# Another order of the same instructions in the first phase, on all five engines

### What does this kernel compute?

```python
def _L0_ffn_ref(x, phi_w, phi_b, expert_w, expert_b):   # x: 8192 tokens x 128 here, after a layer norm
    n, p = 64, 32                                        # experts, slots
    logits = (jnp.einsum('tzd,ed->tze', x, phi_w) + phi_b).reshape(t, z, n, p)
    D = jax.nn.softmax(logits, axis=3)
    C = jax.nn.softmax(logits, axis=2)
    X_tilde = jnp.einsum('tznp,tzd->npd', D, x)
    ...
    Y_tilde = jnp.einsum('npd,ndH->npH', X_tilde, expert_w) + expert_b[:, None, :]
    Y = jnp.einsum('tznp,npH->tzH', C, Y_tilde)
    return Y

xn = _layernorm(x, axis=-1)
s = _L0_attn_ref(xn, L0_attn_Wq, L0_attn_bq)
g = _silu(_L0_ffn_ref(xn, ...))
x = x + s * g
... # a second layer: a gated recurrence, and a feed-forward part
```

### Which lines change?

The loop bodies of `sync1`, `tensor1`, `scalar1`, `vector1` and `gpsimd1`, and GpSimd's written-out last round, list the same calls in another order. No call is added or taken away, and the waits inside the calls, the tiles and the number of buffers stay as they are.

```diff
--- before.py
+++ after.py
@@ -484,14 +484,14 @@
                 for i in range(-3, UNITS // TPB + 3):
                     rows(i - 2, 3)
                     exps_stored(i - 2, 2)
+                    exps_stored(i - 1, 0)
                     exps_stored(i - 2, 3)
-                    exps_stored(i - 1, 0)
                     rows(i - 1, 2)
                     rows_stored(i - 2)
                     rows(i - 1, 1)
                     loaded(i)
+                    exps_stored(i - 1, 1)
                     rows(i, 0)
-                    exps_stored(i - 1, 1)
 
                 for g in range(EARLY):
                     load_experts(e, g, EWA[:, g * EG:(g + 1) * EG, :])
@@ -574,8 +574,8 @@
                                  skip_group_check=True).then_inc(s_xa)
 
                 for i in range(-3, UNITS // TPB + 3):
+                    shift_experts(i - 2, 2, 1)
                     logits(i - 2, 3, 1)
-                    shift_experts(i - 2, 2, 1)
                     x_tilde(i - 2, 0, 0)
                     shift_slots(i - 2, 2, 0)
                     shift_slots(i - 2, 2, 1)
@@ -587,16 +587,16 @@
                     shift_experts(i - 2, 3, 1)
                     x_tilde(i - 2, 1, 0)
                     shift_slots(i - 2, 3, 0)
+                    shift_slots(i - 2, 3, 1)
                     x_tilde(i - 2, 1, 1)
-                    shift_slots(i - 2, 3, 1)
-                    phi_turned(i - 2)
                     turn_max(i - 1, 0)
                     logits(i - 1, 1, 0)
                     shift_experts(i - 1, 0, 0)
+                    logits(i - 1, 1, 1)
                     shift_experts(i - 1, 0, 1)
-                    logits(i - 1, 1, 1)
                     shift_slots(i - 1, 0, 0)
                     x_tilde(i - 2, 2, 0)
+                    phi_turned(i - 2)
                     shift_slots(i - 1, 0, 1)
                     x_tilde(i - 2, 2, 1)
                     logits(i - 1, 2, 0)
@@ -608,8 +608,8 @@
                     shift_slots(i - 1, 1, 0)
                     tiles_turned(i - 1)
                     shift_slots(i - 1, 1, 1)
+                    x_tilde(i - 2, 3, 1)
                     turn_max(i - 1, 2)
-                    x_tilde(i - 2, 3, 1)
                     logits(i - 1, 3, 0)
                     shift_experts(i - 1, 2, 0)
 
@@ -714,43 +714,43 @@
                     sum_log(i - 2, 0)
                     exp_experts(i - 2, 1, 0)
                     exp_experts(i - 2, 1, 1)
-                    normalised(i - 1, 0)
                     sum_inverse(i - 2, 0)
                     shift_kept(i - 2, 1)
                     exp_slots(i - 2, 1, 0)
                     exp_slots(i - 2, 1, 1)
+                    deviation_log(i)
                     max_copied(i - 2, 2)
+                    deviation_inverse(i)
                     sum_log(i - 2, 1)
                     x_tilde_copied(i - 3, 3)
+                    normalised(i - 1, 0)
                     sum_inverse(i - 2, 1)
                     exp_experts(i - 2, 2, 0)
                     exp_experts(i - 2, 2, 1)
+                    normalised(i - 1, 1)
                     exp_slots(i - 2, 2, 0)
                     exp_slots(i - 2, 2, 1)
+                    tiles_high(i - 2)
+                    max_copied(i - 2, 3)
                     shift_kept(i - 2, 2)
-                    tiles_high(i - 2)
-                    normalised(i - 1, 1)
-                    max_copied(i - 2, 3)
-                    sum_log(i - 2, 2)
-                    deviation_log(i)
-                    sum_inverse(i - 2, 2)
                     exp_experts(i - 2, 3, 0)
                     exp_experts(i - 2, 3, 1)
-                    deviation_inverse(i)
+                    sum_log(i - 2, 2)
+                    sum_inverse(i - 2, 2)
                     exp_slots(i - 2, 3, 0)
-                    normalised(i - 1, 2)
-                    max_copied(i - 1, 0)
                     exp_slots(i - 2, 3, 1)
                     shift_kept(i - 2, 3)
+                    max_copied(i - 1, 0)
+                    normalised(i - 1, 2)
                     exp_experts(i - 1, 0, 0)
+                    exp_experts(i - 1, 0, 1)
+                    exp_slots(i - 1, 0, 0)
                     sum_log(i - 2, 3)
+                    shift_kept(i - 1, 0)
+                    sum_inverse(i - 2, 3)
+                    phi_high(i - 2)
+                    exp_slots(i - 1, 0, 1)
                     normalised(i - 1, 3)
-                    sum_inverse(i - 2, 3)
-                    exp_experts(i - 1, 0, 1)
-                    phi_high(i - 2)
-                    exp_slots(i - 1, 0, 0)
-                    shift_kept(i - 1, 0)
-                    exp_slots(i - 1, 0, 1)
 
             def vector1(e):
                 def statistics(i):
@@ -830,14 +830,15 @@
                         slot_sums_of(e, i)
 
                 for i in range(-3, UNITS // TPB + 3):
-                    moments(i + 1)
                     expert_sum(i - 2, 3)
                     tiles_low(i - 2)
+                    moments(i + 1)
                     minus_mean(i)
                     expert_max(i - 1, 1, 0)
                     expert_max(i - 1, 1, 1)
                     slot_max(i - 1, 1)
                     expert_sum(i - 1, 0)
+                    phi_low(i - 2)
                     expert_max(i - 1, 2, 0)
                     expert_max(i - 1, 2, 1)
                     slot_max(i - 1, 2)
@@ -846,7 +847,6 @@
                     expert_max(i - 1, 3, 0)
                     expert_max(i - 1, 3, 1)
                     slot_max(i - 1, 3)
-                    phi_low(i - 2)
                     expert_sum(i - 1, 2)
                     expert_max(i, 0, 0)
                     expert_max(i, 0, 1)
@@ -880,37 +880,37 @@
                     if v is not None:
                         quarter_sum_of(e, v)
 
+                last = UNITS // TPB - 1
                 for i in range(-3, UNITS // TPB + 1):
+                    dispatch(i - 2, 0, 0)
                     quarter_sum(i - 2, 0)
-                    dispatch(i - 2, 0, 0)
                     dispatch(i - 2, 0, 1)
+                    dispatch(i - 2, 1, 0)
                     half_sum(i - 2, 1)
-                    dispatch(i - 2, 1, 0)
+                    dispatch(i - 2, 1, 1)
                     quarter_sum(i - 2, 1)
-                    dispatch(i - 2, 1, 1)
                     half_sum(i - 2, 2)
+                    quarter_sum(i - 2, 2)
                     dispatch(i - 2, 2, 0)
-                    quarter_sum(i - 2, 2)
                     dispatch(i - 2, 2, 1)
                     half_sum(i - 2, 3)
+                    quarter_sum(i - 2, 3)
                     dispatch(i - 2, 3, 0)
-                    quarter_sum(i - 2, 3)
+                    dispatch(i - 2, 3, 1)
                     half_sum(i - 1, 0)
-                    dispatch(i - 2, 3, 1)
-
-                last = UNITS // TPB - 1
-                quarter_sum(last, 0)
+
                 dispatch(last, 0, 0)
                 dispatch(last, 0, 1)
                 half_sum(last, 1)
                 dispatch(last, 1, 0)
+                quarter_sum(last, 0)
+                dispatch(last, 1, 1)
+                dispatch(last, 2, 0)
                 quarter_sum(last, 1)
-                dispatch(last, 1, 1)
-                half_sum(last, 2)
-                dispatch(last, 2, 0)
                 dispatch(last, 2, 1)
                 dispatch(last, 3, 0)
                 dispatch(last, 3, 1)
+                half_sum(last, 2)
 
             def sync01(e):
                 sync0(e)
```

### What did one profiled run look like?

The page is one execution under the profiler, slowest core; times in us unless marked ns, Lnnn a source line. Parts: engine busy times, 40 slices in busy tenths (PEclk is TensorE's granted clock), DMA queues, the critical chain, the costliest instruction groups (busy, mean ns, idle before and its releaser), DMA issues. The chain is left out here.

```text
span 1179.1 us, 17775 instructions
## 1 busy us (share of the span) xinstructions
PE 1150.5 (98%) x5165; PEld 796.8 (68%) x5165; DVE 1029.6 (87%) x1608; ACT 984.0 (83%) x2128; POOL 964.2 (82%) x770
## 2 busy tenths in 40 slices
PE   7999999999999999999989999999999999999996
PEld 6666666566666666666457777777777777777773
DVE  7999999999999999999766778888877888887877
ACT  5877877777767666667668999999999999999998
POOL 3999999898999999999788878878777878777751
PEclk9999999999999999999999999999999999999999
DMA  4435435434424433443764444344444343444420
GB/s 132 167 137 201 152 130 186 156 123 165 155 110 161 156 125 121 161 156 114 224 206 158 130 141 154 115 135 134 144 138 148 116 151 117 136 144 143 139 76 19
DMA packets 125264, 167.38 MB, mean 142 GB/s; under 512 B 7536, under 2 KB 102000, under 8 KB 125040
## 3 DMA queue, kind: packets, MB, share of 16 engines
q1 hardware_dynamic: 123984, 165.71, 41.4%
q10 hardware_dynamic: 1184, 0.53, 0.2%
HBM read 90.71 MB, written 75.50 MB: 141 GB/s over the span
## 5 line engine op out<-in xcount | busy, mean ns | idle before, releaser
L146 POOL TENSOR_TENSOR exp_slots_loaded<-exp_slots_loaded,slot_max 128x1024 f32<-128x1024 f32 x128 | 330.5, 2599 | 9.9 <-DMA exp_slots_loaded<-exp_slots 9.3
L868 POOL TENSOR_TENSOR dd<-ed,rz 128x512 f32<-128x512 f32 x256 | 267.6, 1051 | 24.4 <-ACT rz L698 23.2
L573 PE MATMUL acc<-dd,xns 128*128 128x512 f32 x512 | 261.1, 592 | 0.7 <-POOL dd L868 0.7
L1927 DVE TENSOR_TENSOR clo<-ct,chi 128x512 fp32r<-128x512 f32 x256 | 170.1, 680 | 31.9 <-ACT chi L1595 30.9
L176 POOL TENSOR_TENSOR ch<-exp_slots_loaded 128x512 f32<-128x512 f32 x128 | 165.9, 1296 | 30.6 <-ACT exp_slots_loaded L676 29.6
L805 DVE TENSOR_REDUCE mr<-lg 128x16 fp32r<-128x512 f32 x256 | 168.2, 686 | 18.3 <-PE lg L514 15.9
L667 ACT ACTIVATE ed<-lg 128x512 f32<-128x512 f32 x256 | 145.7, 594 | 39.7 <-PE lg L550 37.8
L676 ACT ACTIVATE exp_slots_loaded<-lg 128x512 f32<-128x512 f32 x256 | 145.4, 594 | 25.7 <-PE lg L559 23.8
L821 DVE TENSOR_REDUCE zd<-ed 128x32 f32<-128x1024 f32 x128 | 154.7, 1209 | 1.5 <-ACT ed L667 1.5
L814 DVE TENSOR_REDUCE mr<-lg 128x32 fp32r<-128x1024 f32 x128 | 155.6, 1216 | 0.0
L1595 ACT ACTIVATE chi<-ct 128x512 fp32r<-128x512 f32 x256 | 147.5, 597 | 7.5 <-PE ct L1229 5.2
(11 more groups left out here) (317 smaller groups left out, 2506.2 us busy)
## 6 DMA issues: line engine op xcount, KB each, us to landing
exp_slots<-exp_slots_loaded SPq DMA_DIRECT2D x128, 512.0 KB, 3.4
exp_slots_loaded<-exp_slots SPq DMA_DIRECT2D x128, 512.0 KB, 3.5
xns<-xn_rows SPq DMA_DIRECT2D x128, 64.0 KB, 1.9
b_xraw<-in_xT SPq DMA_DIRECT2D x16, 256.0 KB, 3.6
out_t<-b_ti SPq DMA_DIRECT2D x15, 256.0 KB, 2.0
expert_w_late<-in_expert_w SPq DMA_DIRECT2D x5, 512.0 KB, 11.4
xn_rows<-slot_sum SPq DMA_DIRECT2D x8, 256.0 KB, 2.5
expert_w_early<-in_expert_w SPq DMA_DIRECT2D x3, 512.0 KB, 5.8
```

The source lines that it names most:

```text
L146: e.tensor_tensor(rows, rows, joined(SM, b)[:, h].unsqueeze(2).broadcast_to([P, TPB, GC * EPC, NP]), ALU.mult).then_inc(s_we)
L573: e.matmul(acc[k][:, :], xns[v % RX][:, :], dd[v % RX][:, bank(k)], start=tile == 0, stop=tile == NT - 1, skip_group_check=True).then_inc( ...
L868: e.tensor_tensor(dd[v % RX][:, bank(k)].rearrange("q (n p) -> q n p", p=NP), ed[v % RD][:, bank(k)].rearrange("q (n p) -> q n p", p=NP), ...
L1927: e.tensor_tensor(clo[g % RC][:, :], ct[c % 2][:, :], hi_f32(chi[g % RC][:, :]), ALU.subtract).then_inc(c_l)
```

### How fast was the old version?

| | us |
|---|---|
| median of 3 runs | 1180.55 (1180.03 to 1183.29) |
| profiled execution, its own time | 1181.29 |
| span of its profile | 1179.1 |

### What was expected?

Only the limiting engine's idle time could go: at most 6 us on TensorE (second 64 units), 0.5 and 3.3 us on VectorE (first 64), ceiling near 9 us. Under half, about 4 us, gave 1176.5 us, range 1171 to 1184 us.

### Faster or slower?

The kernel needs nearly the same time, 0.39% less.

The changed kernel takes 1176.21 us (median of 5, 1175.69 to 1177.59) against 1181.05 us before (median of 5). The ratio is 0.9961, with a 95% interval of 0.995 to 0.9972: 4.8 us less, 0.4%. The spans of the two profiled executions are 1179.1 and 1174.1 us.

A forecast was written before the change was run, and what follows sets the result against it.

The forecast's parts named there:

- about 4 us of idle time taken out of the first phase: First phase: under half of the ceiling near 9 us is counted on, about 4 us, giving 1176.5 us.
- which place, and that TensorE sets the second half: TensorE: x_tilde(3, 1) goes ahead of unit 2's turn; second 64 units: 4.15 us of work in 4.24 us a unit.
- all 40 waits as waits in front of this one turn: TensorE, turn of unit 2's maxima: weight loads waited there for VectorE 40 times, 11.9 us, only part idle in the array.
- how much the second half gives: TensorE, second 64 units: 0.09 us of idle a unit, at most 6 us in all.
- VectorE keeps its work, so the first stretch can give 0.5 us at most: First 64 units: VectorE busy 129.49 of 130 us, then 126.70; at most 0.5 us and 3.3 us to gain.
- a half_sum behind GpSimd's last dispatch is worth 1 us: GpSimd's last round: a half_sum put behind the last dispatch gains about 1 us at the end of the phase.
- The risk that was named: ScalarE's later inverse for dispatch(2): GpSimd and TensorE wait 0.3 us more in 32 rounds, about 1190 us; slower overall 0.18.
- The ceiling in the prediction: First phase: the most that idle time could give, from TensorE's second and VectorE's first 64 units, near 9 us.

### Why was the prediction right in its time, and where its steps were right and wrong?

Forecast were 1176.5 us, as about 4 us of idle time taken out of the first phase; measured were 1176.21 us, 4.8 us less than before (ratio 0.9961, 0.995 to 0.9972). A round below is four units of 128 tokens, 1024 logits for each; rounds 0 to 15 are the first half of the 128 units, rounds 16 to 31 the second.

**The main cause: two swaps of neighbours.** TensorE turns the maxima of unit 2 behind an x_tilde (the product that adds to `acc`) now, not ahead of it, and GpSimd makes that x_tilde's input ahead of a half_sum. These two alone, made in the kernel before, gave 1176.28 us against 1180.52 (ratio 0.9963, 0.9949 to 0.9977), as much as the whole change. Rounds 16 to 30 went from 16.96 to 16.74 us and rounds 1 to 10 from 17.59 to 17.50 us.

**Right: which place, and that TensorE sets the second half.** The prediction named this swap, and held that only part of the weight loads' 11.9 us of waiting for the maxima was idle time of the array. Before, the turn ended 0.34 us behind the shift in front of it in the mean of rounds 16 to 29, where it needs 0.11; with the swap it needed 0.11. The 0.22 us a round that the swaps gave is that idle time. TensorE counts as 99.9% busy from 380 to 540 us before all the while: the bubble shows in the distance between the ends of matmuls, not in the busy share.

**Misread: all 40 waits as waits in front of this one turn.** Only 18 of them, 6.5 us, were in front of the turn of unit 2; 18 others, 4.5 us, were in front of the turn of unit 0, which took its 0.11 us in rounds 16 to 29 all the same. In the changed kernel the same waits come to 17.1 us and the rounds are shorter, so their sum is no measure of the gain.

**Right in size, but blind to a setback: how much the second half gives.** With all lists changed, rounds 16 to 30 gained 0.08 us each, not the 0.22 of the swaps alone. The trace of the changed kernel has a new delay of 0.12 us in front of the second shift to the slots of unit 3, which now stands ahead of an x_tilde and waits for ScalarE's exponential. That this call's place costs it was not shown alone: putting only it back took 1183.49 us, since ScalarE's new list copies the next maxima behind the exponential that the shift feeds, and the array then lost 0.43 us a round waiting for the copy.

**Wrong: "VectorE keeps its work, so the first stretch can give 0.5 us at most".** From 30 to 160 us VectorE was busy 129.49 of 130 us, yet the rounds there became 0.10 us shorter, about 0.8 us in 7.4 rounds. Its busy time held a wait. The minus_mean (four elements in each of 128 partitions, both inputs in SBUF) ended within 15 to 22 ns of the end of a GpSimd half_sum in rounds 1 to 10 of the kernel before, 0.16 us behind the instruction in front of it; when the half_sum was over before, that took 0.05 to 0.07 us. The obvious other reason, that the moments moved on VectorE's own list, made no difference to these rounds (17.48 us a round with them put back, in one run).

**Missed: the one-time call.** The prediction put nothing on phi_turned, TensorE's turn of the last columns of phi, which acts once in the phase. Before, TensorE stood still 1.15 us for it, VectorE then 1.55 us, and round 14 took 18.77 us; changed, it took 17.30. With the call alone put back it took 18.52 us and the kernel 1178.07 us.

**Wrong: a half_sum behind GpSimd's last dispatch is worth 1 us.** The last round became 0.9 us longer, not shorter. The half_sum was worth nothing there: before, GpSimd still waited 0.24 us for the inverse behind it. With GpSimd's old last round put back the round took 12.61 us in place of 13.30, since in the new list a quarter_sum of 0.7 us stands behind the wait for the inverse. With only ScalarE's logarithm of unit 2 put back ahead of the exponentials it took 12.24 us, as the dispatches then began 1.1 us earlier. Each of the two is one run.

**The risk that was named: a late inverse makes GpSimd wait 0.3 us more in every round, and TensorE with it, to 1190 us.** Its first half came about. GpSimd's waits from 380 to 540 us, before (two rows) and after:

```profile
POOL ch L176 <- ACT exp_slots_loaded L676: 4.4, 9, 0.5
POOL dd L868 <- ACT rz L698: 4.0, 19, 0.2
POOL dd L868 <- ACT rz L698: 7.2, 19, 0.4
```

The waits for the inverse grew by 3.2 us in 9.5 rounds, 0.3 us a round, while those in front of a half_sum went away. TensorE did not wait with it: each product of x_tilde ended its usual 0.43 us behind the one in front of it. Only in the last round, where nothing is left to fill the wait, did it reach TensorE. With the inverse early again the kernel took 1183.16 us, in one run, with rounds of 17.88 and 17.00 us for 17.49 and 16.88.

So the total came out close with luck in it. The ceiling in the prediction is not its own sum either: 5.8, 0.5 and 3.3 us make 9.6, not "near 9", and the 4 us were a share of it that nothing fixed. Apart from the two swaps, the change gained 1.6 us in rounds 11 to 15 against the kernel with the swaps alone (86.95 for 88.59 us), and gave back 2.1 us in rounds 16 to 30 (253.2 for 251.1 us) and 0.6 us in the last (13.30 for 12.73 us). These terms, none of them foreseen, cancelled in part: the first phase ended 0.75 us later than with the swaps alone (573.92 for 573.17 us). The medians of the two kernels are 0.07 us apart, which is no difference; behind the first phase their profiles differ by 1.8 us the other way, and that was not explained.

### What carries over to other kernels?

On an engine that counts as full, measure from end to end of its instructions: steps that are longer than that instruction's usual one are the waits, and they name the neighbours to swap. A sum of weight loads' waits does not. Put a call that waits behind one that is ready, on every engine that feeds it, and look at calls that act only once. Lists belong together: undoing one engine's part of a reordering can cost more than the whole brought, so try the smallest pair that covers the wait first.

### What did the runs show of the hardware?

A VectorE instruction with two inputs in SBUF waited for the GpSimd instruction that was running, and the trace counts the wait as busy time. minus_mean (128x4) ended 15 to 22 ns behind the half_sum in rounds 1 to 10 of the kernel before, and 18 to 23 ns behind a quarter_sum in the changed kernel with ScalarE's logarithm early, whatever the length that was left (it took 0.25 and 0.53 us); in the kernels where the half_sum ended before it, it took 0.12 to 0.21 us. The split of the tiles in front of it, which reads one input from PSUM, ran through the same half_sum with its usual step of 0.60 us.

The Trainium skill, page "SBUF — State Buffer", section "Who interferes with whom", says that a VectorE instruction with two SBUF inputs contends with a GpSimd instruction that reads SBUF, and that one with at most one SBUF input, outside the 2-port perf modes, does not contend; it calls the shared pair of ports an exclusive lock. The traces agree, with the numbers above. Here a wait of 0.09 us a round of this kind, over ten rounds, was a fifth of what the whole change gained.
